# Routed experts: routing weights repeated by DMA instead of by a matmul, and a third bank for the up projection

## The diff under test

In the gated stage the weights of a chunk stay in one float32 tile, are turned by four transposes into 16 rows, and are stored to DRAM (`cw_rows`). In the routed stage two DMAs a unit read one row each and repeat it on 64 partitions of a ring of 8 buffers; they are issued when the same unit of the chunk before has been weighed. VectorE multiplies the silu with these weights in SBUF first, and then with the up bank. The matmul, its bank, the tile pick and the tile CWT are gone; the up projection has three banks, and waits for the unit three before instead of two. A step of the pipeline in the gated stage loses four small VectorE instructions.

```diff
# gated stage
+            def store_choice(c):
+                b, n = GATED.at(c, "F cT")
+                sp.wait_ge(emptied[b], n)
+                sp.dma_start(k.cw_rows[:, c - 1], cwT[:]).then_inc(cw_stored, 16)
...
+                if c >= 1:
+                    store_choice(c)
+            sp.wait_ge(cw_stored, 16 * NCH)
             sp.wait_ge(x2_kept, 16 * NCH)
...
-                            last = pe.matmul(bank[0:3 * E2, P * t:P * t + P],
-                                             cw3[:, t].rearrange("p a e -> p (a e)"), identb[:],
-                                             start=True, stop=True)
+                            last = pe.transpose(bank[0:E2, P * t:P * t + P], cw[:, t], ident[:])
...
-                        act.copy(CWT[0:3 * E2, bass.ds((c - 1) * CW, CW)], bank[0:3 * E2]).then_inc(done, 1)
+                        wait(act, cw_stored, 16 * (c - 1))
+                        act.copy(cwT[:], bank[0:E2]).then_inc(done, 1)
...
-            dve.memset(CWT[:], 0.0).then_inc(spread_consts, 1)
...
-                        own.add(stt(cw[:], pr1[:, :, 0:E2], -BIG, pr0[:, :, 0:E2], ALU.is_le, ALU.mult))
-                        own.settle()
-                        own.add(dve.tensor_copy(cw3[:, :, 0], cw[:]))
-                    elif at == (14, 0):
-                        own.settle()
-                        own.add(tt(cw3[:, :, 1], cw[:], cw3[:, :, 0], ALU.subtract))
-                        own.add(tt(cwr[:], cw[:], cw3[:, :, 0], ALU.subtract))
-                        own.settle()
-                        tt(cw3[:, :, 2], cwr[:], cw3[:, :, 1], ALU.subtract).then_inc(routed, 1)
+                        if c >= 2:
+                            b, n = GATED.at(c - 1, "F cT")
+                            dve.wait_ge(emptied[b], n)
+                        stt(cw[:], pr1[:, :, 0:E2], -BIG, pr0[:, :, 0:E2], ALU.is_le, ALU.mult).then_inc(routed, 1)
# routed stage
+WEIGHTS2 = 8
...
-        pick = sb("pick3", [P, U2 - 1, 2, F2], BF16)
+        cwb = sb("cwb", [P, WEIGHTS2, CW])
...
-        psu = [ps(f"psup{i}", [P, 512]) for i in range(2)]
-        psc = ps("psweight", [P, 512])
+        psu = [ps(f"psup{i}", [P, 512]) for i in range(3)]
...
+            def load_weights(c, j):
+                g = (U2 - 1) * c + j
+                wait(sp, gated, U2 * (c - 1) + j + 1)
+                for half in range(2):
+                    sp.dma_start(cwb[F2 * half:F2 * half + F2, g % WEIGHTS2],
+                                 k.cw_rows[2 * j + half, c].partition_broadcast(F2)
+                                 ).then_inc(weights_in[g % WEIGHTS2], 16)
+
+            for j in range(U2 - 1):
+                load_weights(0, j)
...
-            pool.memset(pick[:], 0.0).then_inc(consts, 1)
-            pool.wait_ge(consts, 1)
-            for part in range(3):
-
-                pool.affine_select(out=pick[:], in_=pick[:], compare_op=ALU.not_equal, fill=1.0, base=-E2 * part,
-                                   pattern=[[-2, U2 - 1], [-1, 2], [0, F2]], channel_multiplier=1).then_inc(consts, 1)
-                pool.wait_ge(consts, 2 + part)
...
-            pe.wait_ge(consts, 4)
...
-                    wait(pe, gated, g - 1)
-                    three(psu[b][:], "up", j, XTh[:, chunk], XTl[:, chunk], True, True).then_inc(gate_up, 1)
-
-                def spread(j):
-                    wait(pe, gated, U2 * c + j)
-                    pe.matmul(psc[:], pick[:, j].rearrange("p a f -> p (a f)"), CWT[:, bass.ds(c * CW, CW)],
-                              start=True, stop=True).then_inc(weight, 1)
+                    wait(pe, gated, g - 2)
+                    three(psu[j % 3][:], "up", j, XTh[:, chunk], XTl[:, chunk], True, True).then_inc(gate_up, 1)
...
-                    if j == U2 - 1:
-                        tt(hg[:, n], sg[:, b], psu[b][:], ALU.mult).then_inc(gated, 1)
-                    else:
-                        own.add(tt(tu[:, b], sg[:, b], psu[b][:], ALU.mult))
+                    dve.wait_ge(silu_made, g + 1)
+                    weighted = sg[:, (par + j) % 2]
+                    if j < U2 - 1:
+                        w = (U2 - 1) * c + j
+                        dve.wait_ge(weights_in[w % WEIGHTS2], 32 * (w // WEIGHTS2 + 1))
+                        own.add(tt(tu[:, w % 2], weighted, cwb[:, w % WEIGHTS2], ALU.mult))
                         own.settle()
-                        dve.wait_ge(weight, (U2 - 1) * c + j + 1)
-                        tt(hg[:, n], tu[:, b], psc[:], ALU.mult).then_inc(gated, 1)
+                        weighted = tu[:, w % 2]
+                    tt(hg[:, n], weighted, psu[j % 3][:], ALU.mult).then_inc(gated, 1)
```

More of the change, by code:

```diff
@@ L723, in sem @@
             return ctx.enter_context(nc.semaphore(name))
-        XTh, XTl, ident, CWT = k.XTh, k.XTl, k.ident, k.CWT
+        XTh, XTl, ident = k.XTh, k.XTl, k.ident
         (Wih, Wil), (Woh, Wol) = k.parts["in"], k.parts["out"]
         Wr = sb("Wr", [P, E2])
-        identb = sb("identb", [P, P], BF16)
         wts, ids = sb("wts", [P, 2, TC, L]), sb("ids", [P, 2, TC, L], I32)
@@ L749, in gated_experts @@
         mx8 = sb("mx8b", [P, TC, 8])
-        cw, cwr = sb("cw", [P, TC, E2]), sb("cwr", [P, TC, E2])
-        cw3 = sb("cw3", [P, TC, 3, E2], BF16)
+        cw = sb("cw", [P, TC, E2])
+        cwT = sb("cwT", [E2, CW])
         psH = [ps(f"psH{i}", [P, 512]) for i in range(HELD)]
@@ L758, in gated_experts @@
         x_back = [sem(f"x1_back{i}") for i in range(2)]
-        consts, spread_consts = sem("constants_made2"), sem("wide_constants_made")
+        consts, cw_stored = sem("constants_made2"), sem("choices_stored")
         own_v, own_p = sem("vector_results2"), sem("pool_results2")
@@ L860, in _ @@
         def _(pe):
-            pe.wait_ge(spread_consts, 2)
             pe.wait_ge(loaded, 16)
@@ L928, in _ @@
         def _(act):
-            act.wait_ge(spread_consts, 2)
             def body(c, par, scores, prepare, finish):
@@ L988, in _ @@
             tt, ts, stt = dve.tensor_tensor, dve.tensor_scalar, dve.scalar_tensor_tensor
-            dve.memset(CWT[:], 0.0).then_inc(spread_consts, 1)
             dve.wait_ge(consts, 1)
-            dve.tensor_copy(identb[:], ident[:]).then_inc(spread_consts, 1)
-            dve.wait_ge(spread_consts, 2)
             def body(c, par, scores, prepare, finish):
@@ L1159, in routed_experts @@
         x_back = [sem(f"x2_back{i}") for i in range(2)]
-        consts = sem("constants_made3")
+        weights_in = [sem(f"choice_weights_in{i}") for i in range(WEIGHTS2)]
         own_v = sem("vector_results3")
         gate_up = sem("gate_and_up_filled")
-        weight = sem("weight_spread")
         silu_made = sem("silu_made")
@@ L1200, in _ @@
             fetch(1)
+            def load_weights(c, j):
[7 more added lines that the diff above has]
+                load_weights(0, j)
             def body(c, par, scores, finish):
-                if finish:
-                    prv = 1 - par
-                    if c + 1 < NCH:
+                prv = 1 - par
+                for j in range(U2 - 1):
+                    if j == 5 and finish and c + 1 < NCH:
                         sp.wait_ge(y_made, c)
                         fetch(c + 1)
+                    if c + 1 < NCH:
+                        load_weights(c + 1, j)
+                if finish:
                     sp.wait_ge(x3_made, c)
@@ L1282, in body @@
                         add(j)
-                    if scores and j < U2 - 1:
-                        spread(j)
                     if j == LAG2 + 1 and finish:
@@ L1338, in weigh @@
                 def weigh(j):
-                    g, b, n = U2 * c + j, (par + j) % 2, j % 3
-                    dve.wait_ge(silu_made, g + 1)
+                    g, n = U2 * c + j, j % 3
                     if j >= 3:
@@ L1404, in setup @@
                               for part in ("h", "l"))
+    k.cw_rows = nc.dram_tensor("cw_rows", (E2, NCH, CW), F32, kind="Internal").ap()
     k.gate_rows = nc.dram_tensor("gate_rows", (E1, CW), F32, kind="Internal").ap()
@@ L1428, in program @@
                   {"in": a["w_in"], "out": a["w_out"], "gate": a["w_gate"], "up": a["w_up"], "down": a["w_down"]})
-        k.CWT = ctx.enter_context(nc.sbuf_tensor("CWT", [P, NCH * CW], BF16))
         gated_experts(nc, k, a["ctx_512"], a["itok_BxS2xS_0_7"], a["L0_ffn_Wr"])
```

## What the kernel has to compute

```python
shared = jax.nn.silu(xf @ Sg) * (xf @ Su) @ Sd
probs = jax.nn.softmax(xf @ Wr, axis=-1)
topk_p, topk_i = jax.lax.top_k(probs, K)                     # K = 2 of 16
cw = jnp.zeros((T, n_exp), x.dtype).at[jnp.arange(T)[:, None], topk_i].add(topk_p)
def step(acc, ew):
    wg, wu, wd, c = ew
    y = jax.nn.silu(xf @ wg) * (xf @ wu) @ wd
    return (acc + y * c[:, None], None)
routed, _ = jax.lax.scan(step, jnp.zeros_like(xf), (Wg, Wu, Wd, cw.T))
return (routed + shared).reshape(b, s, d)                    # then x = layernorm(x + this)
```

## The kernel as it stood

| what | value |
|---|---|
| median of 3 runs | 1418.74 us (1418.4 to 1420.01) |
| profiled execution, own time | 1419.0 us |
| its span in the trace | 1417.2 us |
| busy in the span: PE, DVE, ACT, POOL | 86%, 76%, 55%, 32% |
| PE in slices 31 to 39 of 40 (the routed stage) | 9 tenths or more in each |
| matmul psweight (L1269) | x128, median 390 ns |
| VectorE product tu<-sg,psup (L1348) | x128, mean 686 ns |
| VectorE product hg<-tu,psweight (L1351) | x128, median 686 ns |
| GpSimd low part in the routed stage (L1235) | x48, mean 1294 ns |
| store of x2s to DRAM, issue to landing | 256 KB, 2.0 us |
| load of gs from DRAM rows, issue to landing | 256 KB, 4.2 us |

### One profiled run, no edit

The page is one execution under the profiler, slowest core; times in us unless marked ns, Lnnn a source line. Parts: engine busy times, 40 slices in busy tenths (PEclk is TensorE's granted clock), DMA queues, the critical chain, the costliest instruction groups (busy, mean ns, idle before and its releaser), DMA issues. The chain is left out here.

```text
span 1417.2 us, 27311 instructions
## 1 busy us (share of the span) xinstructions
PE 1216.9 (86%) x9778; PEld 882.5 (62%) x9778; DVE 1076.9 (76%) x2754; ACT 775.6 (55%) x1490; POOL 459.9 (32%) x440
## 2 busy tenths in 40 slices
PE   5888888888888864988888888888849999999996
PEld 2556666666566553766665666666637777777774
DVE  1787777777777765888888888888646887887885
ACT  3777777777677622444444444444524555555554
POOL 3011112111112112655555554555631222222222
PEclk9999999999999855999999999999969999999999
DMA  1000001100000003233322233322200100101101
GB/s 47 17 24 24 24 25 33 33 22 22 23 22 30 21 9 105 85 117 101 94 91 83 90 99 119 93 88 83 75 23 1 30 23 23 30 23 23 31 23 23
DMA packets 66743, 69.17 MB, mean 49 GB/s; under 512 B 22704, under 2 KB 40880, under 8 KB 66608
## 3 DMA queue, kind: packets, MB, share of 16 engines
q1 hardware_dynamic: 66608, 67.42, 16.2%
HBM read 54.55 MB, written 12.85 MB: 48 GB/s over the span
## 5 line engine op out<-in xcount | busy, mean ns | idle before, releaser
L843 POOL TENSOR_TENSOR hl<-hg,hh 128x512 fp32r<-128x512 f32 x176 | 235.3, 1341 | 188.8 <-ACT hh L944 187.7
L944 ACT CAST hh<-hg 128x512 fp32r<-128x512 f32 x256 | 155.3, 617 | 219.6 <-DVE hg L1012 219.6
L1012 DVE SCALAR_TENSOR_TENSOR hg<-psH,gs 128x512 f32<-128x512 f32 x256 | 173.1, 681 | 52.2 <-PE psH L906 42.7
L1303 ACT ACTIVATE sg<-psgate 128x512 f32<-128x512 f32 x144 | 85.8, 596 | 152.3 <-PE psup L1257 152.3
L913 PE MATMUL psOut<-hh,Wouth 128*128 128x512 f32 x256 | 109.5, 428 | 52.6 <-POOL hl L843 36.2
L1348 DVE TENSOR_TENSOR tu<-sg,psup 128x512 f32<-128x512 f32 x128 | 87.8, 686 | 72.4 <-ACT sg L1303 72.4
L427 PE MATMUL psP<-ident,PR 128*128 128x128 f32 x512 | 93.2, 310 | 42.6 <-ACT PR L525 42.6
L1235 POOL TENSOR_TENSOR hl<-hg,hh 128x512 fp32r<-128x512 f32 x48 | 62.1, 1294 | 200.1 <-ACT hh L1310 200.1
L285 POOL TENSOR_TENSOR rstd<-vare,minus_half 128x4 f32<-128x4 f32 x16 | 16.3, 1018 | 305.7 <-DVE vare L666 305.7
L441 PEld LDWEIGHTS psO<-VB,PT 128*64 128x64 f32 x2048 | 77.3, 143 | 58.5 <-ACT PT L519 29.7
L519 ACT COPY PT<-psP 128x512 f32<-128x512 f32 x128 | 74.7, 584 | 63.8 <-PE psP L427 63.8
(11 more groups left out here) (201 smaller groups left out, 3082.0 us busy)
## 6 DMA issues: line engine op xcount, KB each, us to landing
gs<-gate_rows SPq DMA_DIRECT2D x128, 256.0 KB, 4.2
xr<-x_rows SPq DMA_DIRECT2D x32, 256.0 KB, 2.6
xin<-in_x SPq DMA_DIRECT2D x32, 128.0 KB, 2.9
x_rows<-x1s SPq DMA_DIRECT2D x16, 256.0 KB, 2.9
x_rows<-x2s SPq DMA_DIRECT2D x16, 256.0 KB, 2.0
out<-x3s SPq DMA_DIRECT2D x32, 128.0 KB, 2.5
wts<-in_ctx SPq DMA_DIRECT2D x32, 64.0 KB, 2.9
ids<-in_itok_BxS2xS SPq DMA_DIRECT2D x32, 64.0 KB, 2.5
```

Of the source, the lines that this page charges most:

```text
L843: pool.tensor_tensor(hl[:, u % 4], hg[:, u % 4], hh[:, u % 4].bitcast(F32), ALU.subtract).then_inc(lo_made["gpsimd"], 1)
L944: act.copy(hh[:, u % 4], hg[:, u % 4]).then_inc(hi_made, 1)
L1012: stt(hg[:, u % 4], psH[u % HELD][:], 0.0, gs[:, u // 2], ALU.max, ALU.mult).then_inc(gated, 1)
```

## Expected

TensorE was taken to bound the routed stage, busy all of 100 us. The terms 29 - 2 + 4 + 3 summed to 34 us, hence 1385 us; no range was given, only an adverse case of about 1435 us.

## On the chip

The kernel now needs 2.9% less time.

The kernel takes 1376.95 us (median of 4 runs, 1375.89 to 1379.62), against 1418.57 before in the same comparison: ratio 0.9711, 95% interval 0.9691 to 0.9731, 41.6 us less. The profile is of the slowest of the four (1379.62 us).

A forecast was written before the change was run, and what follows sets the result against it.

The forecast's parts named there:

- The matmul's term: Routed stage: dropping 128 weight matmuls of 0.23 us takes 29 us off TensorE's path, less 2 us for VectorE meeting GpSimd.
- forecast at 89% busy: Routed stage: VectorE's 1.86 us of work a unit stays the same and must fit in 2.09 us, 89% busy.
- the weight DMAs are issued a chunk ahead: Routed stage: weight loads have some 19 us of lead, against 4.2 us for the larger gate loads.
- The strongest way to the other side: Routed stage: each of 128 new products meets GpSimd, takes 0.6 us more; VectorE needs 2.46 us a unit, kernel about 1435 us.
- two a chunk of some 0.6 us: Routed stage: two meetings a chunk of the SBUF product with GpSimd use most of VectorE's slack; 2 us off the gain.
- The gated stage's term: Gated stage: four short VectorE instructions a chunk go, TensorE's transposes get somewhat longer; 3 us gained over 16 chunks.
- The turn between the stages: Turn into routed stage: TensorE's 7.0 us idle for the 0/1 tile goes, storing the last weights costs about 2; about 4 gained.
- the memset at the start of the gated stage: Memset of CWT: it lay beside loads, so removing it gains nothing.

## Review

### Why the forecast of the time held, and which of its terms were wrong

1. **The forecast was 1385 us; the kernel took 1376.95 us, 41.6 less than before.** Two causes make up most of it: TensorE no longer issues 128 weight matmuls in the routed stage, and VectorE no longer runs four short instructions a chunk in the gated stage. Giving only the matmul's time back, to the kernel with two up banks, cost 23.3 us (1378.0 to 1401.25); putting only the four VectorE instructions back into the kernel after cost 13.8 us (1390.71). The turn between the two stages, read from the traces alone, gave 4.3 us more.

2. **The matmul's term, 29 us less 2, was right in mechanism and 3 to 5 us too large.** TensorE was busy without a gap in the routed stage, and the routed unit went from 2.32 to 2.08 us between starts; VectorE, forecast at 89% busy, was at 88%. The stage got 22.1 us shorter in the profiled execution (353.6 to 331.5 us from its first matmul to the end), and 24.0 and 24.2 in two other kernels with the same routed code (those with the four VectorE instructions back). Taking the matmul out of the kernel before, with no DMA and no SBUF product (every unit then uses the first unit's weights), shortened the stage by 26.9 us (to 326.7, from 1063.9 to the end of the span at 1390.6). So 2.7 to 2.9 us are lost beside that kernel, some 1 us of it in the first chunk, and about 2 us more in the one execution whose clock was lower.

3. **The start of the stage had no term in the forecast.** It counted the time until TensorE's first matmul, and not when VectorE's first product has its operands. VectorE began 6.5 us after the first matmul, when the first weights had landed, though the silu that it multiplies was ready 3.5 us after it (1049.81); TensorE had to wait 1.20 us for a free up bank and 0.96 us for a low part. That the weight DMAs are issued a chunk ahead was true of all chunks but the first. In the profiled execution the granted clock behind these waits was 0.83 in the mean of the next 10 us, between its levels of 1.2 and 2.4 GHz. Matmuls then stood 0.43 us apart instead of 0.23, and ten distances took 3.9 us instead of 2.3 (1056.75 to 1060.63), so an estimate of its price is 1.6 us. In the kernel before less its matmul, which has no such waits, the clock was 1.00 in the same stretch. But the waits alone don't bring the fall: with the four VectorE instructions back TensorE waited 0.96 and 0.97 us there, with two up banks 2.36 us, and the clock was 1.00 in the 10 us behind them. Why it fell in this execution stays open.

4. **The strongest way to the other side did not come about, but its mechanism is there.** The forecast feared that the product with both operands in SBUF is stretched beside GpSimd in every unit, and 1435 us. (By its own terms that is about 1430: 128 x 0.14 = 18 us more than before, less the 4 and 3 of the other two places.) Here are two units of the kernel after, first one where GpSimd is at work when the product starts, then one where GpSimd starts only as the product ends:

```profile
1252.47 1.56 POOL L1235 TENSOR_TENSOR hl<-hg,hh 128x512 fp32r<-128x512 f32 x1 [4.95 <-ACT hh L1302]
...
1253.52 1.07 DVE L1341 TENSOR_TENSOR tu<-sg,cwb 128x512 f32<-128x512 f32 x1
...
1258.08 0.69 DVE L1341 TENSOR_TENSOR tu<-sg,cwb 128x512 f32<-128x512 f32 x1 [0.25 <-DVE hl L1352]
...
1258.64 1.29 POOL L1235 TENSOR_TENSOR hl<-hg,hh 128x512 fp32r<-128x512 f32 x1 [4.61 <-ACT hh L1302]
```

   The product takes 1.07 us beside a running GpSimd subtraction and 0.69 alone; it ends 0.56 us after GpSimd (1254.59 against 1254.03), so most of its work came after GpSimd's end. The Trainium skill says so in "SBUF — State Buffer", section "Who interferes with whom": a VectorE instruction with two SBUF inputs contends with a GpSimd instruction that reads SBUF, and the later one is blocked. The trace agrees. But such meetings are few: 15 of the 128 products took 1.05 to 1.07 us, about one a chunk, where the forecast had counted two a chunk of some 0.6 us for the 2 us that it took off. The mean over 128 products is 732 ns, 46 more than the 686 of the old first product, about 6 us of VectorE's time in the whole stage. How much of that reached the kernel's time was not measured by itself; all that the later chunks lost beside the kernel without DMA and SBUF product is 1.8 to 2.2 us.

5. **The gated stage's term was the one that failed: 3 us were forecast and 14.6 came.** The step called the four instructions short and gave no working for its 3 us. By their own durations (0.20 to 0.23 us each) they are 0.87 us a chunk, 14 us in 16; to count 3 is to take most of that as hidden, and nothing was hidden. VectorE ran them between the routing choice and the next gated unit: 1.02 us from the choice to that unit before, 0.14 after, and ScalarE, which waits for that unit, stood idle 2.66 us before and 1.78 after. That is 0.88 us a chunk, 14.1 us in 16 chunks. With the four instructions back the stage took 455.9 us between its first and last output copy, against 443.6 without them and 457.1 before. With them back but the signal of the choice ahead of them it was 455.9 us again, so this is VectorE's time and not the later signal. The longer transposes on TensorE and the additional store showed no price of their own: they are in place in both of these kernels.

6. **The turn between the stages was right: 4 us were forecast, 4.3 measured.** The building of the 0/1 tile is gone from TensorE's way, and the store of the last weights, about 2 us, came in. No run tested this by itself. That the memset at the start of the gated stage lay beside loads and was worth nothing was right as well: from attention's last copy of XTh to the first gated matmul it was 13.8 us before and 13.9 after (536.00 to 549.78, 537.54 to 551.40).

7. **The third bank is a small cause.** With two up banks and the old wait the kernel took 1378.0 us, 1 more, and its routed stage 291.2 us between the first and last output copy, against 289.4 to 289.8 with three. The forecast gave it no term.

The sum came out within 8 us by luck: the gated term was too small by 12 us and the routed one too large by 3 to 5, with opposite signs.

### What to carry to other kernels

Before short instructions are priced at next to nothing, look at which long instruction stands behind them in their engine's list, and whether another engine waits for that one. Four of 0.2 us stood there in each of 16 chunks and were worth all of their 0.88 us. A load that is "a chunk ahead" is not ahead for the first chunk: its landing has to be set beside the first consumer. Moving work off a full engine is priced by its issue distance (0.23 us here, where the row gives 0.39 as duration), and that price was an upper bound here: of 29 us so counted, 22 to 24 came. And a profile is of one execution: the one here held a lower clock for a few us, which the same routed stage did not show in two other kernels.

### What the runs showed of the hardware that was not expected

GpSimd is slowed in such meetings too: its subtraction took 1387 ns in the mean after, 1294 before, and 1.56 us in the unit shown, where it started while a product of VectorE ran. In the kernel before less its matmul, which has no SBUF product, it was 1297 ns (1100 to 1340 us).

A matmul of 128x128 by 128x512 in bf16 cost TensorE about what one with float32r operands of the same shape did: in the unit before, the two together took 0.46 us from start to start, and the float32r ones behind them 0.23 each. Put back into 128 units it cost less, 23.3 us or 0.18 each; where the other 0.05 went was not traced.
